# The last tile of a recommender kernel in four units of 32 samples instead of two halves of its fields

## What was changed

The last tile is cut into four units of 32 samples (16 of each half of the batch tile). Each gather of the last tile brings four fields of 32 samples; a unit has six such gathers, and units 0 and 2 have a seventh with two fields of 64 samples, so the number of gathers stays 26. Each unit is transposed, copied and put through one Gram round before the next. The top layer's sums of the first 96 samples are made apart from those of the last 32; the first half of them stands ahead of unit 3's transposes in TensorE's list. The row indices of the last tile are made by eight small DVE additions in place of one, and two iotas of GpSimd go. The counts of warming matmuls in the last tile change. The host lays out the indices of the last tile to match.

```diff
-UNITS = 2
-UNIT = HALF // UNITS
+UNITS = 4
+UNIT = P // UNITS
+SIDE = UNIT // 2
+COLS = FIELDS // UNITS
...
-WARM = {TILES - 2: (0, 12, 4, 1, 1), TILES - 1: (0, 7, 3, 1, 1)}
+WARM = {TILES - 2: (0, 12, 4, 1, 1), TILES - 1: (2, 6, 6, 1, 1)}
 TO_GRAM, TO_TOP = 4, 5
+
+
+UNIT_COLS = [[24 // UNITS * n + g for g in range(COLS)] + [24 + n // 2] * (n % 2 == 0) for n in range(UNITS)]
+EARLY = (UNITS - 1) * SIDE
...
-        def evacuate_unit_chunk(copy, c, kk):
-
-            f0, f1 = CHUNKS[c]
-            src = ps_trans[c % 2][:, :].rearrange("p (m q h b) -> p m q h b", m=BANK // P, q=2, h=2)
-            for u in range(UNITS):
-                slots = [s for s in range(f0 + kk, f1, 2) if s // (FIELDS // 2) == u]
-                if not slots:
-                    continue
-                m0, n, f = (slots[0] - f0) // 2, len(slots), 1 + 2 * (slots[0] % (FIELDS // 2))
-                for h in range(2):
-                    dst = feats[D * h:D * (h + 1), UNIT * u:UNIT * (u + 1), f:f + 4 * n]
-                    dst = dst.rearrange("p b (m r) -> p m r b", r=4)[:, :, 0:2, :]
-                    last = copy(dst, src[D * kk:D * (kk + 1), m0:m0 + n, :, h, :])
+        def evacuate_unit(copy, n, kk):
+
+            src = ps_trans[n % 2][D * kk:D * (kk + 1), 0:COLS // 2 * P]
+            src = src.rearrange("p (m q h b) -> p h m q b", m=COLS // 2, q=UNITS, h=2)
+            for h in range(2):
+                dst = feats[D * h:D * (h + 1), SIDE * n:SIDE * (n + 1), 1:1 + 2 * UNITS * (COLS // 2)]
+                dst = dst.rearrange("p b (m k q) -> p k m q b", m=COLS // 2, k=2, q=UNITS)
+                last = copy(dst[:, kk], src[:, h])
             return last
+
+        def evacuate_shared(copy, n):
+
+            src = ps_trans[n % 2][0:D, COLS // 2 * P:(COLS // 2 + 1) * P]
+            src = src.rearrange("p (w e h b) -> p h w e b", w=2, e=2, h=2)
+            for h in range(2):
+                dst = feats[D * h:D * (h + 1), SIDE * n:SIDE * (n + 2), SLOTS - 2:SLOTS]
+                last = copy(dst.rearrange("p (w b) e -> p w e b", w=2), src[:, h])
+            return last
+
+        def top_part_of(m, n):
+
+            if n == 0:
+                return slice(0, EARLY), ps_top_parts[m][:, :, 0:EARLY]
+            return slice(EARLY, HALF), ps_trans[m][:, 0:UNIT].rearrange("p (h b) -> p h b", h=2)
...
+            t = TILES - 1
+            pool.wait_ge(rows_made, 2 + 2 * UNITS)
+            for n in range(UNITS):
+                pool.wait_ge(chunk_gathered[n], 16 * (CHUNKS[n][1] - CHUNKS[n][0]) * t)
+                for col in UNIT_COLS[n]:
+                    at = t * FIELDS + col
+                    pool.indirect_dma_start(out=gathered[:, at * D:(at + 1) * D], out_offset=None, in_=rows,
+                                            in_offset=bass.IndirectOffsetOnAxis(ap=row_idx[:, at:at + 1], axis=0))\
+                        .then_inc(chunk_gathered[n], 16)
...
             t = TILES - 1
             dense_parts(t)
-            odd_fields(1, t, evacuate_unit_chunk)
             hidden_relu(t)
             dense_out_relu(t)
             store_scores(t - 1)
-            for r in range(ROUNDS // 2):
-                gram_round(r, t)
-            odd_fields(2, t, evacuate_unit_chunk)
-            odd_fields(3, t, evacuate_unit_chunk)
-            for r in range(ROUNDS // 2, ROUNDS):
-                gram_round(r, t)
-            top_relu(t)
+            gram_round(0, t)
+            for n in range(1, UNITS):
+                odd_unit(n, t)
+                if n == UNITS - 1:
+                    part_relu(t, 0)
+                gram_round(n, t)
+            part_relu(t, 1)
             store_scores(t)
...
-            nc.vector.tensor_tensor(row_idx[:, b:e], clamped[:, b:e], last_base[:, :], ALU.add)\
-                .then_inc(rows_made, 1)
+            for q in range(UNITS):
+                part = slice(UNIT * q, UNIT * (q + 1))
+                base = field_base[part, 0:24].rearrange("p (o g q) -> p q o g", o=1, q=UNITS)[:, q]
+                nc.vector.tensor_tensor(row_idx[part, b:b + 24].rearrange("p (n g) -> p n g", n=UNITS),
+                                        clamped[part, b:b + 24].rearrange("p (n g) -> p n g", n=UNITS),
+                                        base.to_broadcast([UNIT, UNITS, COLS]), ALU.add).then_inc(rows_made, 1)
+                nc.vector.tensor_tensor(row_idx[part, b + 24:e], clamped[part, b + 24:e],
+                                        field_base[part, 24 + q % 2:25 + q % 2].to_broadcast([UNIT, 2]), ALU.add)\
+                    .then_inc(rows_made, 1)
...
+            def even_unit(n, t):
+                dve.wait_ge(chunk_transposed[n], t + 1)
+                if n % 2 == 0:
+                    evacuate_shared(nc.vector.tensor_copy, n)
+                evacuate_unit(nc.vector.tensor_copy, n, 0).then_inc(trans_evac_dve, 1)
...
             t = TILES - 1
-            even_fields(1, t, evacuate_unit_chunk)
-            for r in range(ROUNDS // 2):
-                gram_round(r, t)
-            even_fields(2, t, evacuate_unit_chunk)
-            even_fields(3, t, evacuate_unit_chunk)
-            for r in range(ROUNDS // 2, ROUNDS):
-                gram_round(r, t)
-            top_relu(t)
+            gram_round(0, t)
+            for n in range(1, UNITS):
+                even_unit(n, t)
+                gram_round(n, t)
+            part_relu(t, 0)
+            part_relu(t, 1)
...
+            def transpose_unit(t, n):
+
+                pe.wait_ge(trans_evac_dve, NC * t + n + 1)
+                pe.wait_ge(trans_evac_act, NC * t + n + 1)
+                keep_warm(t, n, n % 2)
+                pe.wait_ge(chunk_gathered[n], 16 * ((CHUNKS[n][1] - CHUNKS[n][0]) * t + len(UNIT_COLS[n])))
+                for m in range(COLS // 2):
+                    at = (t * FIELDS + UNIT_COLS[n][2 * m]) * D
+                    last = nc.tensor.transpose(ps_trans[n % 2][:, m * P:(m + 1) * P], gathered[:, at:at + 2 * D], ident[:, :])
+                if n % 2 == 0:
+                    at = (t * FIELDS + UNIT_COLS[n][COLS]) * D
+                    last = nc.tensor.transpose(ps_trans[n % 2][0:D, COLS // 2 * P:(COLS // 2 + 1) * P],
+                                               gathered[:, at:at + D], ident[:, :])
+                last.then_inc(chunk_transposed[n], 1)
...
+            def top_part(t, m, n, rounds):
+
+                if m == 0:
+                    pe.wait_ge(dense_out_made, t + 1)
+                else:
+
+                    pe.wait_ge(score_stored, t + 1)
+                part, to = top_part_of(m, n)
+                nc.tensor.matmul(to, wt1d_sb[:, m * P:(m + 1) * P], dense_out_parts[:, :, part], start=True, stop=False)
+                pe.wait_ge(gram_evac_dve, ROUNDS * t + rounds + 2)
+                pe.wait_ge(gram_evac_act, ROUNDS * t + rounds + 2)
+                for j in range(SLABS):
+                    last = nc.tensor.matmul(to, wt1p_sb[:, j * TM1 + m * P:j * TM1 + (m + 1) * P], gram_parts[:, j, :, part],
+                                            start=False, stop=(j == SLABS - 1))
+                last.then_inc(top_summed[m], 1)
...
             t = TILES - 1
-            transpose_chunk(t, 1)
             score(t - 1)
             hidden_layer(t)
             dense_out_layer(t)
-            gram_rounds(t, range(ROUNDS // 2), 2)
-            transpose_chunk(t, 2)
-            transpose_chunk(t, 3)
-            gram_rounds(t, range(ROUNDS // 2, ROUNDS), NC)
-            top_layer(t)
+            gram_rounds(t, (0,), 1)
+            for n in range(1, UNITS):
+                if n == UNITS - 1:
+                    top_part(t, 0, 0, n)
+                transpose_unit(t, n)
+                gram_rounds(t, (n,), n + 1)
+            top_part(t, 1, 0, UNITS - 1)
+            for m in range(2):
+                top_part(t, m, 1, UNITS)
             score(t)
```

More of the change, by code:

```diff
@@ L53, in rec_kernel @@
         field_base = sb("field_base", [P, FIELDS], i32)
-        last_base = sb("last_base", [P, FIELDS], i32)
         wrap = sb("wrap", [P, TILES * FIELDS])
@@ L81, in rec_kernel @@
         ps_top = [ps_mlp[m][:, 0:P] for m in range(2)]
+        ps_top_parts = [ps_top[m].rearrange("p (h b) -> p h b", h=2) for m in range(2)]
+        top_parts = top[:, :].rearrange("p (m h b) -> p m h b", m=2, h=2)
+        gram_parts = gram[:, :].rearrange("p (j h b) -> p j h b", j=SLABS, h=2)
+        dense_out_parts = dense_out[:, :].rearrange("p (h b) -> p h b", h=2)
         ps_hidden = ps_mlp[0][:, P:2 * P]
@@ L172, in _ @@
             pool.iota(field_base[:, :], pattern=[[VOCAB, FIELDS]], base=0, channel_multiplier=0).then_inc(base_made, 1)
[L174 to L179, removed]
             pool.memset(ident[:, :], 0.0).then_inc(ident_zeroed, 1)
@@ L183, in _ @@
                                base=0, pattern=[[-1, P]], channel_multiplier=1).then_inc(ident_made, 1)
[L184 to L188, removed]
+            for t in range(TILES - 1):
```

(58 more changed lines are left out.)

## What the kernel has to compute

```python
# 26 tables of 12500 rows of 64 floats; batch 2048
emb = emb_tables[jnp.arange(26)[:, None], x_cat]          # gather: 26 x 2048 rows
emb = jnp.transpose(emb, (1, 0, 2))
dense_embed = price[:, None] @ Wp + bp
feats = jnp.concatenate([emb, dense_embed[:, None, :]], axis=1)   # (2048, 27, 64)
gram = jnp.einsum('bid,bjd->bij', feats, feats)
interactions = gram[:, _IU, _JU]                          # 351 pairs, i < j
h = relu(dense_embed @ W1 + b1)                           # 128
dense_out = relu(h @ W2 + b2)                             # 64
t = relu(concatenate([interactions, dense_out], 1) @ Wt1 + bt1)   # 256
out = (t @ Wt2 + bt2)[:, 0]
```

## The kernel as it stood

| | before |
|---|---|
| time, median of 3 | 876.74 us (874.41 to 876.84) |
| profiled execution, its own time | 877.59 us |
| profiled execution, span | 875.4 us |
| GpSimd (POOL) busy | 430.4 us, 49% of the span |
| TensorE (PE) busy | 261.2 us, 30% |
| ScalarE (ACT) busy | 237.1 us, 27% |
| VectorE (DVE) busy | 191.5 us, 22% |

### Profiler output for the unedited kernel

How to read it: one execution, slowest core, us unless ns; L and a number is a source line. 1 busy time by engine, 2 the same in 40 slices (tenths; PEclk the granted TensorE clock), 3 DMA queues, 4 the chain that set the end, 5 groups by cost and what they waited for, 6 DMA issues and landing times.

```text
span 875.4 us, 5935 instructions
## 1 busy us (share of the span) xinstructions
PE 261.2 (30%) x1932; PEld 212.8 (24%) x1932; DVE 191.5 (22%) x668; ACT 237.1 (27%) x755; POOL 430.4 (49%) x425
## 2 busy tenths in 40 slices
PE   0300010000200010100010001217777676777777
PEld 0200000000200000100000001106566565656665
DVE  2100000000000000000000000005555656555554
ACT  1100000000000000100000000017777778677665
POOL 6777777777777777777787877400000000000000
PEclk9955555555555555555555555557977879798899
DMA  5333333333233232232322231100000000000000
GB/s 126 27 26 26 26 26 26 27 27 27 25 24 23 23 24 23 23 25 22 25 22 25 23 25 24 15 0 1 1 1 1 1 1 1 1 1 1 1 1 1
DMA packets 14367, 16.34 MB, mean 19 GB/s; under 512 B 7169, under 2 KB 7425, under 8 KB 14209
## 3 DMA queue, kind: packets, MB, share of 16 engines
q0 software_dynamic: 13312, 13.66, 19.0%
q1 hardware_dynamic: 578, 2.19, 0.7%
q10 hardware_dynamic: 448, 0.14, 0.1%
HBM read 15.95 MB, written 0.01 MB: 18 GB/s over the span
## 4 chain that ended last, share of the span: by engine, by line
issue 32%; another core or an unknown queue 31%; PE 17%; ACT 12%; DVE 5%; POOL 3%; DMA 1%; POOLq 0%
ACT gram L128 12%; PE ps_mlp L429 7%; PE ps_gram L411 3%; POOL gathered L195 3%; DVE feats L138 2%; DVE gram L128 2%; PE ps_trans L380 2%; PE ps_trans L369 1%; PE ps_mlp L437 1%; PE ps_mlp L422 1%; PE ps_mlp L386 1%; DMA gathered<-in_table,row_idx 0%; DMA raw_idx<-in_x_cat 0%; ACT feats L153 0%
## 5 line engine op out<-in xcount | busy, mean ns | idle before, releaser
L195 POOL DMA_INDIRECT gathered<-in_table,row_idx x416 | 429.2, 1032 | 129.2 <-issue 127.6
L128 ACT COPY gram<-ps_gram 32x56 f32<-32x56 f32 x512 | 133.5, 261 | 363.3 <-remote 214.4
L128 DVE COPY gram<-ps_gram 32x56 f32<-32x56 f32 x512 | 131.6, 257 | 378.6 <-remote 214.9
L411 PE MATMUL ps_gram<-feats 64*128 64x128 f32 x1024 | 88.9, 331 | 233.1 <-issue 186.7
L411 PEld LDWEIGHTS ps_gram<-feats 64*128 64x128 f32 x1024 | 79.6, 234 | 242.3 <-issue 188.5
L429 PE MATMUL ps_mlp<-gram,wt1p_sb 128*128 128x128 f32 x448 | 78.1, 339 | 180.0 <-DVE gram L128 146.8
L429 PEld LDWEIGHTS ps_mlp<-gram,wt1p_sb 128*128 128x128 f32 x448 | 70.5, 245 | 187.2 <-DVE gram L128 175.2
L138 ACT COPY feats<-ps_trans 64x256 f32<-64x256 f32 (+1 forms) x120 | 54.1, 451 | 138.2 <-issue 73.3
L138 DVE COPY feats<-ps_trans 64x256 f32<-64x256 f32 (+1 forms) x120 | 45.5, 379 | 115.6 <-issue 48.3
L380 PE MATMUL ps_trans<-ident,gathered 128*128 128x128 f32 x208 | 44.0, 322 | 66.3 <-DMA gathered<-in_table,row_idx 33.5
L380 PEld LDWEIGHTS ps_trans<-ident,gathered 128*128 128x128 f32 x208 | 27.5, 159 | 75.6 <-issue 73.0
(11 more groups left out here) (24 smaller groups left out, 55.5 us busy)
## 6 DMA issues: line engine op xcount, KB each, us to landing
gathered<-in_table,row_idx POOLq DMA_INDIRECT x416
price_bc<-in_price SPq DMA_DIRECT2D x1, 1024.0 KB, 5.3
wt1p_sb<-in_wt_pairs SPq DMA_DIRECT2D x1, 896.0 KB
raw_idx<-in_x_cat SPq DMA_DIRECT2D x1, 195.0 KB, 2.7
w_sb<-in_w ACTq DMA_DIRECT2D x2, 32.0 KB
wt1d_sb<-in_wt_dense ACTq DMA_DIRECT2D x1, 64.0 KB
raw_idx<-in_x_cat SPq DMA_DIRECT2D x1, 13.0 KB, 1.9
consts_sb<-in_consts ACTq DMA_DIRECT2D x1, 4.5 KB
```

The source lines that it names most:

```text
L128: last = copy(gram_to[QUAD * c:QUAD * (c + 1), :, RG * r:RG * (r + 1), :, s], gram_from[r % 2][QUAD * s:QUAD * (s + 1), :, :, s, 0:SLABS, c])
L195: pool.indirect_dma_start(out=gathered[:, at * D:(at + 1) * D], out_offset=None, in_=rows, in_offset=bass.IndirectOffsetOnAxis(ap=row_idx[ ...
L411: last = nc.tensor.matmul(ps_gram[r % 2][:, h * BANK + g * P:h * BANK + (g + 1) * P], group, group, start=True, stop=True)
```

## Forecast, written ahead of the run

It took the last tile's path as setting the end: four chained rounds move the last Gram copies from 868.06 to 878.2 us, about 7 us still following, stated as 9.6 us more; 886.0 us, 8 in 10 between 880.0 and 893.0.

## On the chip

Change in run time: +1.4%.

| | before | after |
|---|---|---|
| median of 10 runs of each | 878.23 us (874.41 to 882.28) | 890.47 us (889.33 to 892.18) |
| profiled execution, its own time | 877.59 us | 893.71 us |
| profiled execution, span | 875.4 us | 891.7 us |
| ratio to before | | 1.0139 (95% interval 1.0119 to 1.0158) |

The kernel is slower by about 12.2 us (0.0139 x 878). The page's slices after the change show the same two stages as before, gathers and then everything else. Each slice is a little longer than before, as the span is, so the digits around the end of the gathers shift too.

The account below looks back on a forecast made before the run.

Parts of the forecast that it names:

- Where the change acts: Last tile alone: gathers stay at 416, and everything in that tile is on the path that sets the end.
- The new chain: Last tile: four rounds, each 2.2 us of copies, about 1.0 of feature copies, 1.2 until the next Gram copies.
- round 0's Gram copies: Last tile: round 0 starts 0.4 us earlier, without a second feature copy before it, at 855.45; copies end at 857.65 us.
- round 1's: Last tile: round 1's Gram copies end at 862.15 us.
- unit 2's transposes: Last tile: six warming matmuls (2.8 us) and the transposes end at 863.4 us, later than round 1's copies.
- round 2's Gram copies: Last tile: they end at 868.45 us, after warming and transposes that outlast round 1's copies.
- round 3's: Last Gram copies end at 878.2 us, after top sums, warming, transposes, feature copies (1.0), Gram (1.3) and copies (2.2).
- The prediction's addition: Last Gram copies end at 868.06 us before, 878.2 after; path behind stays about 7 us; given as 9.6 us more.
- TensorE's work inside the chain: Ahead of the last unit's feature copies: first top sums about 1.65 us, six warming matmuls 2.8, transposes 0.6.
- Weight loads of the 32-sample sums: End of last tile: top sums of 32 samples save little, as loading their weights takes 1.64 us in each half.
- The way to a faster kernel: During gathers: seven more DVE instructions shift its program, a tile more (about 17 us) done, 869 us; over 0.3% faster: 0.05.

## Review

### Why the prediction was right

**Main cause.** The change is slower by 12.2 us because it turned the last tile's two overlapped passes into one chain of four and put TensorE work inside that chain: top sums of 96 samples and six warming matmuls stand in TensorE's list ahead of the last unit's transposes, so DVE waits 6.55 us for that unit. The low granted clock that TensorE had in parts of the tile made this work longer, by an estimated 4.3 us of the 13.5 by which the tile grew; no run changes the clock alone. Putting only the sums behind the last Gram round gave back about 4.5 us (1.0139 to 1.0088 of before). With three warming matmuls instead of six as well, the kernel stood at 1.0058; with the top layer unsplit too, at 1.0039; and with two passes and their warming counts again, the new gathers kept, at 0.9992. By these ratios, times 877 us, the loss parts into 4.5 us for the early sums, 2.6 for the warming, 1.7 for the split top layer and about 4.1 for the four rounds in a chain (12.9 together, since two passes with the new gathers stand 0.7 us, within noise, under the kernel before). They are differences of medians whose intervals are about 2 us to each side, and each holds only in the order in which the edits were added: without any warming before the last two units, and the sums left where the change has them, the loss was also only 7.4 us. The 4.1 us are not the chain alone either: with four rounds, three warming matmuls and the top layer unsplit, the copies of units 2 and 3 still waited 1.34 and 1.18 us for TensorE.

The profiles give a second measure: the last tile, from the score matmuls of tile 14, the tile before it, to the last activation. It took 21.0 us before and 34.5 after the change; 30.8 with the early sums put behind the last Gram round, 29.3 with three warming matmuls too, 27.2 with the top layer unsplit too, and 22.7 with two passes. The steps of 3.7, 1.5, 2.1 and 4.5 us lie within 1.1 us of those of the medians; each comes from one execution of a kernel, with its own falls of the clock.

**Where the change acts.** The prediction said that only the last tile counts. The stage after the gathers began at 587.21 us before and at 586.89 after, and the tile itself grew from 21.0 to 34.5 us. Right. The 2.7 us by which the two profiles differ between these two places are read as scatter, since in the profiles of the five edited kernels the tile starts between 849.7 and 852.5 us.

**The new chain.** It was predicted link by link from durations of the old trace, all at full clock. From tile 14's score matmuls on (852.28 before, 855.00 after), in us:

| end of | predicted | measured |
|---|---|---|
| round 0's Gram copies | 5.4 | 5.2 |
| round 1's | 9.9 | 10.0 |
| unit 2's transposes | 11.1 | 12.6 |
| round 2's Gram copies | 16.2 | 17.7 |
| round 3's | 25.9 | 28.7 |

The links follow one another in the order that was predicted. The copies were sized right: 2.2 us for a round, 0.96 us for a unit and 1.49 with the shared fields.

The prediction's addition does not close: its last Gram copies end at 868.06 us before and 878.2 after, with the same path behind both, which is 10.1 us more and not the 9.6 that it gives. Measured, round 3's copies ended 2.8 us later in the tile than predicted (28.7 against 25.9), and the path behind them to the last activation took 5.8 us against 5.2 before; 10.1, 2.8 and 0.6 make the 13.5.

**The term that was mis-sized: TensorE's work inside the chain.** Six warming matmuls were put at 2.8 us; those before unit 2 took 4.54 us and those before unit 3 3.27 us. The 96-sample sums were put at 1.65 us and took 2.97 us. All three ran wholly or partly at a lower granted clock, which stood in no term of the sum. The forecast of 886.0 us is 4.5 us under the median, mostly for want of such a term; that the measured 890.5 lies inside the range owes to the range's width, up to 893.0. Stretches of the changed kernel (window, length, busy PE, PEld, DVE, ACT, POOL, granted clock, DMA share, GB/s):

```profile
859.00:861.50 2.50, 0.38 (x4) 0.14 (x2) 2.13 (x7) 2.16 (x7) 0.00 (x0) 1.00 0.00 0
...
862.60:865.00 2.40, 2.40 (x9) 1.97 (x7) 2.11 (x8) 2.13 (x8) 0.00 (x0) 0.57 0.00 0
...
871.00:872.80 1.80, 0.00 (x0) 0.00 (x0) 1.63 (x7) 1.65 (x7) 0.00 (x0) 1.00 0.00 0
872.80:874.40 1.60, 1.53 (x9) 1.56 (x9) 0.00 (x0) 0.00 (x0) 0.00 (x0) 0.62 0.00 0
874.40:876.00 1.60, 1.60 (x8) 1.60 (x8) 0.00 (x0) 0.00 (x0) 0.00 (x0) 0.50 0.00 0
...
886.00:888.20 2.20, 2.12 (x14) 1.99 (x14) 0.04 (x1) 0.00 (x0) 0.00 (x0) 0.69 0.00 0
```

Twice TensorE had stood idle for about 2.2 us while others copied, and the clock fell from 1.00 to 0.50, the lower of its two levels (1.2 GHz), soon after its next work began, near 863 and 873.2 us; 0.57, 0.62 and 0.69 are means over a stretch that holds both levels. The third fall, at 887 us, came with TensorE busy for at least 0.88 of each microsecond since 881. In the kernel before the granted clock was 1.00 from 855 to 873.3 us. What it cost is an estimate against the same groups at full clock: six warming matmuls 2.86 us (with the early sums put behind the last Gram round), 96-sample sums 1.80, 32-sample sums 1.72, score 0.60. The differences are 1.7, 0.4, 1.2, 0.6 and 0.4 us (the last score took 1.01): 4.3 us together. With the 10.1 us of the predicted links this makes 14.4, and the tile grew by 13.5, so the other links came out 0.9 us shorter than predicted. The Trainium skill, "TensorE: Matmul & The Clock Gate", section "What's actually happening", says that the throttled state is the default and that activity is what releases it; the first two falls, right behind idle stretches, agree with it, and the third, at 887 us under a busy TensorE, does not.

**Weight loads of the 32-sample sums.** The prediction said that 32 samples would save little. Fourteen of these instructions took 1.72 us against 1.80 for 96 or 128 samples at full clock, and their weight loads 1.64 us in each case. Right. The split also adds two groups of sums. In the changed kernel neither stands behind the last Gram copies, as one 96-sample group ran ahead of the last unit's transposes and one beside these copies; with both behind the last Gram round the split cost about 1.7 us. The Trainium skill, same page, section "LDWEIGHTS (loading the stationary operand)", puts the time of a weight load by its columns alone; the trace agrees in that 128 columns cost the same whatever follows. By its formula a load would be an estimated 107 ns; the traces have 117 ns at full clock and 219 ns where the clock was 0.50, and the measurements decide.

**The way to a faster kernel** was a shift of DVE's program against the gathers, so that a tile more would be done while they run. It did not happen: the stage after the gathers began at the same time to 0.3 us.

### What to carry to other kernels

Before cutting a tail into smaller units, ask whether the next unit's input will be ready before the last one's output is copied. In this kernel, where the same two engines do both copies, four units made a chain, and two double rounds gave the time of before back. Each engine works its list in order, so work that can wait, early sums and warming matmuls alike, belongs behind the transposes that another engine is waiting for, and warming hides only as long as it is shorter than the copies beside it, at the clock that it really gets. When a new schedule lets TensorE idle, cost its next matmuls at the lower clock too, and count weight loads, not samples, for a part of a batch.

### What the hardware showed that was not expected

Weight loads slow down with the granted clock as matmuls do. Fourteen of 128 columns took 1.64 us at 1.00, and with no warming before the last units they took 3.06 us where the clock was 0.50 (219 ns each against 117):

```profile
868.07 3.06 PEld L506 LDWEIGHTS ps_mlp<-gram,wt1p_sb 128*128 128x128 f32 x14 [2.21 <-DVE gram L137]
```

The clock also fell under TensorE while it was busy. In the kernel with the early sums put behind and three warming matmuls it was 1.00 from 872 to 874.3 us, with TensorE busy all the time on sums of 96 and then 32 samples, and 0.50 from 875.5, with the last 32-sample sums taking 3.07 us. The last 32-sample sums met such a fall in each profile with the split top layer: 2.29 us in the changed kernel, 2.15 with only the sums put behind, 2.83 with no warming before the last units, against 1.72 to 1.75 for the group before. What made it fall there was not tried.

Nor does a wait of one length always bring a fall. Ahead of the top layer TensorE stood idle for 2.90 us in the kernel before and for 2.94 us in the one with two passes and the new gathers:

```profile
868.23 1.80 PE L429 MATMUL ps_mlp<-gram,wt1p_sb 128*128 128x128 f32 x14 [2.90 <-ACT gram L128]
```

```profile
867.92 2.48 PE L493 MATMUL ps_mlp<-gram,wt1p_sb 128*128 128x128 f32 x14 [2.94 <-ACT gram L137]
```

In the first profile the clock stayed at 1.00 to the end of the work; in the second it was 0.50 from 869 to 872 us.
